# Attention and mixture of experts in one kernel: first halves of W1 copied by DMA, late routing in two passes, a reordered handover

## The edit

The first half of W1 for tiles 2 to 8 is fetched by a DMA that SyncE issues behind its attention loop: for even tiles to a place of its own (`w1_ahead`), for odd ones to `w1_now`. The marks of the late slots take half their old place and are made in two passes, 12 of each 16 by VectorE and 4 by ScalarE; TensorE sums them after tiles 3 and 4. The constants and the attention weights are loaded in parts, some of them and the last part of wmod later. The low parts of the last matrix and the first tile's preparation stand ahead of the last chunk on VectorE; GpSimd's first gathers, gathers 4 and 5 and part of the tile constants stand earlier. TensorE has 12 filler matmuls fewer between the stages.

```diff
+BY_DMA = range(2, TA)
+MARKED = 12
+LATE_PASSES = ((range(0, 12), range(16, 20)), (tuple(range(12, 16)) + tuple(range(20, 28)), range(28, 32)))
...
+        def first_half_of(n):
+            if n in BY_DMA and n % 2 == 0:
+                return w1_ahead, w1_ahead
+            now = w1_now.rearrange("p i (h f) -> p i h f", h=DK)
+            return now[:, :, :, 0:F // 2], now
...
                     if n == 1:
-                        sp.dma_start(cst[:], consts).then_inc(s_const, 16)
-                        sp.dma_start(wqkv_sb, wqkv).then_inc(s_wqkv, 16)
+                        sp.dma_start(cst[:, 0:P], consts[:, 0:P]).then_inc(s_const, 16)
+                        sp.dma_start(wqkv_sb[:, 0], wqkv[:, 0]).then_inc(s_wq, 16)
+                        sp.dma_start(wqkv_sb[:, 1], wqkv[:, 1]).then_inc(s_wk, 16)
+                        sp.dma_start(wr_sb[:], wr).then_inc(s_wr, 16)
+                        sp.dma_start(wqkv_sb[:, 2], wqkv[:, 2]).then_inc(s_wqkv, 16)
                         sp.dma_start(bqkv_sb[:], bqkv).then_inc(s_wqkv, 16)
-                        sp.dma_start(wr_sb[:], wr).then_inc(s_wr, 16)
                     if n == 3:
...
+                        sp.dma_start(wmod_sb[:, :, 5 * D:6 * D], wmod[:, :, 5 * D:6 * D]).then_inc(s_cmod[2], 16)
+                        sp.dma_start(cst[:, 2 * P:NCONST], consts[:, 2 * P:NCONST]).then_inc(s_rest, 16)
...
             slots(sp, *ATT, slot)

             sp.wait_ge(s_wlo, NM)
-            sp.wait_ge(s_ids, 2)
+            sp.wait_ge(s_routed, 1)
+            sp.wait_ge(s_qkp, NCH)
+            for n in BY_DMA:
+                if n > 2:
+                    sp.wait_ge(s_hp, 2 * (n - 2) + 1)
+                m = sp.value_load(tile_matrix[0:1, n:n + 1], min_val=0, max_val=NM - 2)
+                sp.dma_start(first_half_of(n)[0],
+                             w[:, bass.ds(m + 1, 1)].rearrange("p a i (h f) -> p (a i) h f", h=DK)[:, :, :, 0:F // 2]
+                             ).then_inc(s_w1_ahead[n % 2], 16)
...
+            first_gathers()
             second_deviations(NCH // B - 2)
-            first_gathers()
...
             gather(3)
+            constants_of(1)
             second_deviations(NCH // B - 1)
-            constants_of(1)
+            pool.wait_ge(s_o, NCH)
+            gather(4)
             constants_of(2)
             modulate(NCH - 4, 0, NCH // B - 2)
-            modulate(NCH - 3, 1, NCH // B - 2)
-            pool.wait_ge(s_o, NCH)
-            gather(4)
-            constants_of(3)
-            late_places()
             pool.wait_ge(s_sx[0], 16 * (NCH // B))
             pool.wait_ge(s_xn2, NCH - 1)
             gather(5)
+            constants_of(3)
+            modulate(NCH - 3, 1, NCH // B - 2)
+            late_places()
             modulate(NCH - 2, 0, NCH // B - 1)
             modulate(NCH - 1, 1, NCH // B - 1)
...
+            def marks(which):
+                these = LATE_PASSES[which][1]
...
+                for i, n in enumerate(these, MARKED):
+                    last = act.activation(in_slot[:, i, :], con("slot_no"), ACT.Abs,
+                                          bias=minus_slot[:, n - 16:n - 15])
...
+                for i, n in enumerate(these, MARKED):
+                    last = act.activation(in_slot[:, i, :], in_slot[:, i, :], ACT.Relu,
+                                          bias=con("token_code")[:, n:n + 1], scale=minus_code[:, n - 16:n - 15])
...
-                if (k, u) == (FULL, 1):
-                    level()
-                    lo_piece(NM, 1, 0, last=True)
-                    lo_piece(NM, 1, 1, last=True)
-                    first_matrix = matrix_number(0)
...
+                if (k, u) == (FULL, 0):
+                    first_tile(matrix_number(0))
...
-                if (k, u) == (FULL, 1):
-                    first_tile(first_matrix)
...
             def copy_w1(m, n, i):
+                if i == 0 and n in BY_DMA:
+                    return
...
-            keep_busy("k", 8)
             pe.wait_ge(s_routed, 1)
...
-            keep_busy("k", 12)
+            keep_busy("k", 8)
...
-                        pe.wait_ge(s_w1, 2 * n + i + 1)
+                        if i == 0 and n in BY_DMA:
+                            pe.wait_ge(s_w1_ahead[n % 2], 16 * (n // 2 if n % 2 == 0 else (n - 1) // 2))
+                        else:
+                            pe.wait_ge(s_w1, copies_of_w1(n, i))
...
-                    if n == LATE_IN - 1:
-                        late_numbers()
+                    if n in (LATE_IN - 2, LATE_IN - 1):
+                        late_numbers(n - LATE_IN + 2)
```

More of the change, by code:

```diff
@@ L57 @@
 _at = 0
-for _name, _n in (("ident", P), ("before", P), ("ones", P), ("slot_no", P), ("tile_no", TA + 1), ("late_no", TB), ("weight8", NE),
+for _name, _n in (("ident", P), ("ones", P), ("before", P), ("slot_no", P), ("tile_no", TA + 1), ("late_no", TB), ("weight8", NE),
                   ("token_code", NCH), ("late_unit", UNITS)):
@@ L273, in build @@
         w1_now = w[:, NM]
+        w1_ahead = wqk_b[:, 1].rearrange("p i m k d -> p (i m k d)").rearrange("p (i h f) -> p i h f", i=2, h=DK)
         w1_other = wqk_b[:].rearrange("p b i m k d -> p (b i m k d)").rearrange("p (i c) -> p i c", i=2)
@@ L300, in build @@
         b1_max, b1_all, x_all = small[:, 16:16 + NE], small[:, 24:24 + NE], small[:, 32:34]
-        w_most = small[:, 34:35]
+        w_most, k_most = small[:, 34:35], small[:, 52:53]
         bits, x_most = small[:, 36:37], small[:, 40:44]
@@ L323, in build @@
         s_const, s_x = sem("constants_landed"), [sem(f"x_landed_{b}") for b in range(4)]
+        s_rest, s_wq, s_wk = sem("other_constants_landed"), sem("wq_landed"), sem("wk_landed")
         s_cmod = [sem(f"wmod_part_landed_{i}") for i in range(3)]
@@ L347, in build @@
         s_w1 = sem("w1_half_copied")
+        s_w1_ahead = [sem(f"w1_first_half_landed_{i}") for i in range(2)]
+        s_minus, s_distance, s_act_bits = map(sem, ("minus_slot_ready", "slot_distance_ready", "slots_hot_by_scalar"))
         s_w1_other = sem("w1_of_other_half_copied")
@@ L423, in build @@
         tile_f = pick[:, 216 + 2 * TB:216 + 2 * TB + UNITS]
-        in_slot = wqk_b[:].rearrange("p b i m k d -> p (b i m k d)").rearrange("p (n s) -> p n s", s=P)
+        in_slot = wqk_b[:, 0].rearrange("p i m k d -> p (i m k d)").rearrange("p (n s) -> p n s", s=P)
+        minus_slot, minus_code = place_at[:, 0:NCH // 2], place_at[:, NCH // 2:NCH]
         block = ctx.enter_context(nc.Block())
@@ L458, in part_piece, with copies_of_w1 @@
             return piece(w[:, bass.ds(m, 1), part, :].rearrange("p a c -> p (a c)"), i)
+        def first_half_of(n):
[3 more added lines that the diff above has]
+            return now[:, :, :, 0:F // 2], now
+        def copies_of_w1(n, i):
+            return 2 * n + i + 1 - len([k for k in BY_DMA if k <= n])
         def last_half(c):
@@ L528, in _ @@
             sp.wait_ge(s_wlo, NM)
-            sp.wait_ge(s_ids, 2)
+            sp.wait_ge(s_routed, 1)
[7 more added lines that the diff above has]
+                             ).then_inc(s_w1_ahead[n % 2], 16)
+            sp.wait_ge(s_ids, 3)
             sp.wait_ge(s_routed, 2)
@@ L617, in first_gathers, with constants_before_scales @@
                 gather(1)
+            def constants_before_scales():
+                pool.wait_ge(s_floor, 1)
+                pool.tensor_tensor(b1_sb[:], b1_sb[:], hid_unit.unsqueeze(2).to_broadcast([P, NE, FK]),
+                                   ALU.mult).then_inc(s_prep, 1)
+                pool.memset(tile_consts[:, :, FK + 1:FK + 2], 0.0).then_inc(s_prep, 1)
             def tile_constants():
                 pool.wait_ge(s_wscale, NM)
+                pool.wait_ge(s_prep, 2)
                 of_scale = w_scale[:].rearrange("p (e a) -> p e a", a=2)
@@ L627, in tile_constants @@
                                    ALU.mult).then_inc(s_prep, 1)
[L628 to L631, removed]
+                pool.wait_ge(s_prep, 4)
                 pool.tensor_tensor(tile_consts[:, :, FK:FK + 1], tile_consts[:, :, FK:FK + 1],
@@ L665, in slot @@
                     inverse_deviations(j, s_mv1, mv1, rs1, s_rs1s, s_rs1)
+                if (k, u) == (4, 1):
+                    constants_before_scales()
                 early_places(B * k + u)
@@ L758, in _ @@
             act.dma_start(gamma_sb, gamma).then_inc(s_gamma, 16)
-            for i, (a, b) in enumerate(((0, 2 * D), (2 * D, 5 * D), (5 * D, 6 * D))):
+            for i, (a, b) in enumerate(((0, 2 * D), (2 * D, 5 * D))):
                 act.dma_start(wmod_sb[:, :, a:b], wmod[:, :, a:b]).then_inc(s_cmod[i], 16)
@@ L859, in slot @@
                 if k == -1:
-                    act.wait_ge(s_wqkv, 32)
+                    act.wait_ge(s_wk, 16)
+                    act.wait_ge(s_wq, 16)
                     act.wait_ge(s_ss, 1)
@@ L873, in _ @@
             slots(act, *ATT, slot)
+            token_hi(0, 0)
             second_norm(NCH - 4, NCH // B - 2, 0)
```

(71 more changed lines are left out.)

## The program it belongs to

```python
def _L0_attn_ref(x_seq, Wq, bq, Wk, bk, Wv, bv, gamma):
    q = relu(x_seq @ Wq.T + bq); k = relu(x_seq @ Wk.T + bk); v = x_seq @ Wv.T + bv
    s, z = gamma * s + k_t v_t^T, gamma * z + k_t        # a scan over 2048 tokens
    return (q_t s) / (q_t . z + EPS)
def _L0_ffn_ref(x, Wr, br, W1, b1, W2, b2):              # 8 experts, 256 -> 1024 -> 256
    expert_idx = argmax(xf @ Wr.T + br)
    h = relu(einsum('td,efd->etf', xf, W1) + b1)
    y = einsum('etf,efd->etd', h, W2) + b2
    return y[expert_idx, arange(tokens)]
x = x + ga * attn(layernorm(x) * (1 + ca) + sa)          # x: 2 x 2048 x 256
x = x + gb * ffn(layernorm(x) * (1 + cb) + sb)
```

## The kernel as it stood

| | before |
|---|---|
| runs, us | 443.0, 443.2, 440.56; median 443.0 |
| profiled execution: its time, and its span | 441.3, 439.5 |
| PE, DVE, ACT, POOL busy | 411.4, 370.7, 309.8, 272.4 us |
| granted clock of TensorE, mean | 0.99 of full speed |

### Its profile

The page is one execution under the profiler, slowest core; times in us unless marked ns, Lnnn a source line. Parts: engine busy times, 40 slices in busy tenths (PEclk is TensorE's granted clock), DMA queues, the critical chain, the costliest instruction groups (busy, mean ns, idle before and its releaser), DMA issues.

```text
span 439.5 us, 14448 instructions
## 1 busy us (share of the span) xinstructions
PE 411.4 (94%) x4702; PEld 369.5 (84%) x4702; DVE 370.7 (84%) x1023; ACT 309.8 (71%) x775; POOL 272.4 (62%) x456
## 2 busy tenths in 40 slices
PE   7989899999999999887969789999999999999993
PEld 3989789999999888774858678999899999999993
DVE  3878999999999999999689998887877867867773
ACT  1557899999999889865665557777567557557770
POOL 2022688888888788747768457776646646645342
PEclk9999999999999999999989999999999999999997
DMA  8824356555555564302123123422412412220000
GB/s 280 279 99 139 139 163 195 171 170 180 170 170 169 168 199 131 130 26 84 50 70 103 50 61 98 147 75 79 144 47 69 159 41 73 66 62 28 25 21 27
DMA packets 23495, 50.06 MB, mean 114 GB/s; under 512 B 4347, under 2 KB 16892, under 8 KB 20864
## 3 DMA queue, kind: packets, MB, share of 16 engines
q1 hardware_dynamic: 17856, 34.98, 24.2%
q0 software_dynamic: 4608, 12.59, 9.4%
q10 hardware_dynamic: 960, 1.57, 1.0%
HBM read 34.45 MB, written 13.11 MB: 108 GB/s over the span
## 4 chain that ended last, share of the span: by engine, by line
PE 72%; DVE 12%; POOL 4%; DMA 4%; issue 4%; ACT 1%; POOLq 1%; DVEq 0%; ACTq 0%
PE ps_o L1965 18%; PE ps_va L1987 9%; PE ps_qk L1987 9%; PE ps_qk L1866 8%; PE ps_o L1821 5%; PE ps_kv L1828 5%; PE ps_va L1875 4%; PE ps_va L1849 3%; PE ps_o L1817 3%; DMA w<-in_wmod 2%; PE ps_k L1965 2%; DVE wqk_b L1205 2%; DMA arena<-token_rows,slot_token 2%; PE ps_k L1839 1%; PE ps_x L1731 1%
## 5 line engine op out<-in xcount | busy, mean ns | idle before, releaser
L1965 PE MATMUL ps_o<-w,arena 128*128 x840 | 100.0, 275 | 3.4 <-DVE arena L1511 2.2
L1965 PEld LDWEIGHTS ps_o<-w,arena 128*128 128x128 f16 x840 | 80.2, 99 | 15.7 <-issue 6.4
L888 ACT ACTIVATE arena<-ps_qk,arena 128x128 f32<-128x128 f32 (+1 forms) x132 | 37.4, 366 | 48.3 <-PE ps_qk L1987 43.7
L1511 DVE TENSOR_TENSOR arena<-arena 128x512 f16<-128x512 f32 (+1 forms) x66 | 48.3, 732 | 26.4 <-ACT arena L897 26.2
L742 POOL TENSOR_TENSOR arena<-arena 128x256 f32<-128x256 f32 x35 | 34.7, 991 | 43.4 <-DVE arena L1679 43.2
L748 POOL DMA_INDIRECT out_rows<-arena,slot_token x36 | 39.4, 1095 | 31.5 <-POOL arena L742 28.1
L1537 DVE COPY w<-w 128x2048 f16 x72 | 52.4, 728 | 4.0 <-PE ps_qk L1987 2.5
L1987 PE MATMUL ps_va<-arena,w 128*128 128x128 f16 (+1 forms) x864 | 53.5, 217 | 0.0
L897 ACT ACTIVATE arena<-arena 128x512 f16<-128x512 f32 (+1 forms) x72 | 45.0, 625 | 12.0 <-DVE arena L1521 9.9
L1987 PE MATMUL ps_qk<-arena,w 128*128 128x128 f16 (+1 forms) x864 | 53.0, 216 | 0.3 <-ACT arena L888 0.3
L1154 DVE SCALAR_TENSOR_TENSOR w<-w,w_scale 128x512 f16<-128x512 f32 x64 | 52.4, 822 | 0.1
(11 more groups left out here) (288 smaller groups left out, 902.0 us busy)
## 6 DMA issues: line engine op xcount, KB each, us to landing
w<-in_w_raw SPq DMA_DIRECT2D x16, 1024.0 KB, 5.4
token_rows<-arena SPq DMA_DIRECT2D x64, 128.0 KB, 2.9
arena<-in_x SPq DMA_DIRECT2D x32, 128.0 KB, 2.3
wqk_b<-w SPq DMA_DIRECT2D x3, 1024.0 KB, 4.8
b_sb<-in_b2b SPq DMA_DIRECT2D x1, 1024.0 KB, 5.1
w<-in_wmod ACTq DMA_DIRECT2D x1, 768.0 KB, 8.4
w<-in_wqkv SPq DMA_DIRECT2D x1, 768.0 KB, 8.2
arena<-token_rows,slot_token POOLq DMA_INDIRECT x36, 3.5
```

The source lines that it names most:

```text
L888: last = act.activation(hid[:, f, 0:tokens(n)], bank[("qk", "va")[h]][:, (f % 4) * P:(f % 4) * P + tokens(n)], ACT.Relu, bias=consts_now[: ...
L1511: dve.tensor_tensor(hid_parts[of], whole, hi, ALU.subtract).then_inc(s_hlo, 1)
L1965: last = pe.matmul(y[:, 0:D], hid_parts[:, r % 2, b, f, :], w[:, bass.ds(m, 1), a, f * D:(f + 1) * D].rearrange("p a d -> p (a d)"), start ...
```

## Timing with the edit

New time over old: 1.0177, so slower.

| | before | after |
|---|---|---|
| runs, us | 443.0, 443.2, 440.56, 442.99 | 450.33, 449.69, 448.91, 449.21 |
| median, us | 443.0 | 449.45 |
| ratio | | 1.0177, interval 1.015 to 1.0204 |
| profiled execution: its time, its span | 441.3, 439.5 | 450.33, 448.5 |
| granted clock of TensorE, mean | 0.99 | 0.971 |

The medians are 6.45 us apart. The two profiled executions are 9.0 us apart: the one before is the second fastest of its five times, the one after the slowest of its four.

A forecast was written before the change was run, and what follows sets the result against it. TensorE was taken to bound the second layer stage, with VectorE holding up its later tiles. Minus 5 us there and 7.5 to 8.5 lost, small gains inside, gave plus 2.5 to 3.5 over 443.0: 445.5 us, range 440.5 to 451.

The forecast's parts named there:

- a stall at tile 2 behind the last store: Second layer stage: tile 2 waits for a transfer SyncE issues behind the last store; tile 3 begins 8 to 9 us later.
- the likeliest case: Whole kernel: time within 1% of the kernel before, at 0.53; slower by more at 0.33, faster by more at 0.14.
- tile 0 starts sooner: Start of second layer stage: two small gains, about 1 us from the first transfer and about 2 us from the first tile.
- last store issued: SyncE's attention loop: issue of the last normalised rows' store ended at 234.52 before; with the 3 us above, near 231.
- tile 2 starts: Second layer stage: after the store, value load and half a 4.8 us transfer, say 3 us, tile 2 begins near 234.5.
- tile 3 starts: Second layer stage: tile 3 began at 231.22 before, now near 240, 8 to 9 us later.
- from the start of tile 3 to that of tile 8 takes less: Later tiles on TensorE: VectorE sheds seven copies and eight of 32 marks; 5 of 6.9 us come back.
- the unlikely case: Slow side: TensorE's clock drops in 12 us of standstill, transfers slow, marks delay hidden values, 2 of 7 us back; about 451 us.
- The 1 us that was to come off again: GpSimd's additions running less disturbed: 1 us less off tile 3's delay of 8 to 9 us.

## Review

### Why the prediction was wrong

The mechanism that decides, a stall at tile 2 behind the last store, was found, but its size was not: the forecast was 2.5 us more, with less than 1% of change as the likeliest case, and the kernel got 6.45 us slower (443.0 to 449.45), 9.0 us in the two profiled executions. The steps that failed are the time from the last store to tile 2 (6.0 us, not 3) and the clock in the stall (2.1 us, not counted).

**The main cause.** The first half of W1 for tiles 2 to 8 is fetched by transfers that SyncE issues behind its attention loop. SyncE issues in program order, and that loop ends with the store of the last normalised rows, which GpSimd makes only after the late places (its part of the routing of the late tiles). So tile 2's weights were asked for at 232.52, TensorE stood idle for 20.1 us, and its clock fell to half. With the transfers for tiles 2 to 5 issued ahead of the last stores, and nothing else changed, the kernel took 435.57 us instead of 449.45; with the copies back on VectorE, 440.17.

| step | forecast | measured in the profiled executions |
|---|---|---|
| tile 0 starts sooner | 3 us | 4.0 us (210.06 to 206.06) |
| last store issued | near 231 | 231.27 |
| tile 2 starts | near 234.5 | 237.27 |
| tile 3 starts | near 240 | 244.92 |
| from the start of tile 3 to that of tile 8 takes less | 5 us | 4.7 us (35.8 to 31.0) |
| the whole | 2.5 to 3.5 us more | 9.0 us: tile 8 starts at 275.96 for 266.82 |

**The start.** The transfer of the modulation weights with 0.5 MB less beside it was to give 1 us: the first steady attention matmuls came 1.35 us sooner (29.94 to 28.59). Near the end of attention 0.9 us of that lead was left (199.88 for 200.81). Taking the first tile ahead of the last chunk and gathering earlier was to give 2 us; from there to tile 0 the lead grew by 3.1 us, to 4.0. A part of this may be the 12 filler matmuls that no longer stand ahead of tile 0, which the forecast did not name; no run separates them.

**The queue.** That the last store waits for GpSimd, and that the late places stay ahead of it, held. Making the last rows ahead of the late places moved rows, store, transfer and tile 2 together by 4 to 6 us and the kernel to 444.81 us. That the store would go out near 231 came true by luck: it was to move with the earlier start of tile 0, and that lead did not reach it. ScalarE's normalisation of chunk 30 waited 4.0 us for GpSimd's rows of chunk 28, which now stand behind gather 4, and tile 1's hidden values queued behind it. VectorE began the late ranks at 222.52, no sooner than before (222.48), though tile 0 had started 4 us sooner. The last rows were ready 3.2 us sooner (230.85 for 234.09) for other reasons: a gather of 1.3 us no longer stood between the late places and them, which with its pause gives 1.5; the four operations that make them took 3.0 us instead of 4.4, which gives 1.4; and the late places ended 0.3 us sooner. The forecast took off up to 1 us more for such faster operations, but there was no lead of 3 us for that to be added to.

**The failed step, first part: the transfer.** "Value load and half of a 4.8 us transfer, say 3 us" was too little. From the end of the last store's issue to tile 2 it was 6.0 us: 1.25 until the transfer was issued, and 4.75 until the matmuls ran. Halving a duration assumed that it goes by the bytes alone: half of 4.8 is 2.4, and the median of the later transfers of this size was 3.3 us. The first was slower still, with a second transfer and two gathers issued within 1.5 us. With the second one held back the matmuls ran after 3.9 us, but so they did with fillers in the gap and the second one in place, and the time of the kernel did not change (449.6 us), so what takes the rest stays open. Tile 2 started 2.8 us later than forecast.

**The failed step, second part: the clock.** Tile 3 was put 5.5 us behind tile 2, as in steady state, with the clock's loss kept for the unlikely case. After the 20 us of standstill the granted clock was 0.50, the level of 1.2 GHz, and tile 3 came 7.65 us behind. With 85 filler matmuls in the gap the clock stayed at 1.00, the level of 2.4 GHz, and the distance was 5.52. So this term is 2.1 us, and belonged in the sum. The kernel before had shown it: after 3.9 us without a matmul its granted clock was 0.83 from 220 to 230, and the next 24 matmuls of a half layer took 1.99 us instead of 1.50. The Trainium skill, "TensorE: Matmul & The Clock Gate", section "Why this matters for your kernels", says that idle gaps between bursts of matmuls send the clock back to half rate; the traces agree (0.50 from 230 to 240, 1.00 with fillers).

The two parts are the 4.9 us by which tile 3 came later than forecast. The 1 us that was to come off again, and did not, is most of the rest. That the profiled executions lie 9.0 us apart and the medians 6.45 is the spread of the runs: the profiled one was 1.7 us below the median before and 0.9 above it after.

**The gain.** Between the starts of tiles 3 and 8 lay 31.0 us instead of 35.8, close to the 5 us forecast, but that this is VectorE's relief is not shown. VectorE, which the five tiles had waited for, had stood idle for 16 us ahead of that stretch. In the kernel with the transfers early, which has the same copies on VectorE and no stall, the same stretch took 35.9 us. What taking the copies off VectorE was worth without the stall is the 4.6 us between the two kernels above, 440.17 and 435.57.

The Trainium skill, "DMA: Bandwidth & Descriptors", section "Rules for kernel authors", advises to issue a transfer early and wait on its semaphore late. This case agrees: the same transfers cost 9.3 us against VectorE's copies when they stood last in the queue, and gained 4.6 us (440.17 to 435.57) when they stood early enough.

### What to carry to other kernels

Before work goes from a busy engine to a DMA, follow the issuing engine's program up to that instruction: the transfer starts no sooner than the last wait ahead of it, whoever needs it. Before a lead is carried over to a later event, look for another engine's queue in between: the 4 us won at tile 0 here did not reach the late ranks. Where a forecast has TensorE stand still, put in the slow restart as well, and take a transfer's time from one of its size beside the traffic of that moment, not as a fraction of a larger one.

### What the runs showed of the hardware

- A transfer of 512 KB from SBUF to SBUF landed after 3.3 us, one of 1024 KB after 4.8 us (medians of three each): half the bytes took two thirds of the time. From the issue of the first 512 KB transfer to the matmuls that waited for it, four kernels took 3.4 to 4.75 us.
- GpSimd's four operations on 128x256 elements that make the last rows took 0.94 to 1.17 us each before, while VectorE worked, and 0.72 us each in the changed kernel, while VectorE stood idle. But with the last rows ahead of the late places they took 0.72 to 0.77 us although VectorE ran the late ranks; there three of VectorE's operations on 128x8 elements took 0.57 to 0.70 us instead of 0.16 or 0.17. In both cases one of the two engines took longer; which operations do this to each other no run isolates, and GpSimd's spans are rough.
- At half the granted clock TensorE's 24 matmuls of a half layer took 2.72 us instead of 1.50.
